# Projection weights loaded ahead of the gathers, their splitting placed between the first tiles, residual additions placed behind the norm

### What is the reference?

```python
w = weights[conditions]                      # 32 matrices of 32 x 32, one per batch
hid = jnp.einsum('bct,bcd->bdt', x, w)
h = hid * lax.rsqrt(mean(hid * hid) + EPS) * ln1_w
q, k, v = h @ Wq.T, h @ Wk.T, h @ Wv.T       # 16 heads of 16, causal attention follows
...
x = x + hid + mlp_out                        # then layer 2: adapters, 16 experts (top 4), shared expert
```

### Which lines change?

SyncE no longer waits for the second gather before it issues the three weight loads, which now follow the loads of x. ScalarE and VectorE split the weights between the squares and the block diagonals of tiles 0 to 3, with the norm's `root(0)` and `mean_square(0)` behind them. VectorE adds tiles 1 to 3 to the residual behind the first norm and the last block diagonals. TensorE multiplies tile 4 behind the turn of the first half instead of ahead of it.

```diff
             sp.dma_start(res[:, 4:8, :], xt[:, 4:8, :]).then_inc(ld_x[1], 16)
 
-            sp.wait_ge(gathered[1], 16)
             for i, n in enumerate(("WqT", "WkT", "WvT")):
                 sp.dma_start(wqkv[:, i], halves(n)).then_inc(ld_wqkv, 16)
...
-            def square_hid(h):
-                for i in range(4 * h, 4 * h + 4):
+            def square_hid(h, a=0, b=4):
+                for i in range(4 * h + a, 4 * h + b):
...
-            square_hid(0)
+            square_hid(0, 0, 2)
+            qkv_high(0)
+            square_hid(0, 2, 3)
+            qkv_high(1)
+            square_hid(0, 3, 4)
             root(0)
-            qkv_high(0)
-            qkv_high(1)
             keep_hT(0)
...
-            for i in range(5):
-                on_batches(i)
-                if i >= 2:
-                    add_hid(i - 2)
...
+            for i in range(3):
+                on_batches(i)
+            add_hid(0)
+            dve.wait_ge(ld_norm, 16)
+            qkv_low(0)
+            on_batches(3)
+            qkv_low(1)
             mean_square(0)
             normalize(0)
-            for i in range(5, TILES):
+            for i in range(4, TILES):
                 on_batches(i)
-            add_hid(3)
-            dve.wait_ge(ld_norm, 16)
-            qkv_low(0)
-            qkv_low(1)
+            for i in range(1, 4):
+                add_hid(i)
             low_hT(0)
             mean_square(1)
             normalize(1)
...
-            for i in range(5):
+            for i in range(4):
                 gathered_hid(i)
...
             turn_hid(0)
-            for i in range(5, TILES):
+            for i in range(4, TILES):
                 gathered_hid(i)
             pe.wait_ge(cond_ready, 6)
             pe.wait_ge(res_added, 4)
```

### What did one profiled run look like?

How to read it: one execution, slowest core, us unless ns; L and a number is a source line. 1 busy time by engine, 2 the same in 40 slices (tenths; PEclk the granted TensorE clock), 3 DMA queues, 4 the chain that set the end, 5 groups by cost and what they waited for, 6 DMA issues and landing times.

```text
span 359.1 us, 6372 instructions
## 1 busy us (share of the span) xinstructions
PE 302.0 (84%) x1969; PEld 251.7 (70%) x1969; DVE 240.5 (67%) x657; ACT 200.9 (56%) x431; POOL 151.8 (42%) x120
## 2 busy tenths in 40 slices
PE   0699999888979999988899998369999999989600
PEld 0378655445547988978678888159999999989500
DVE  2498678889566467652697899937667676667325
ACT  1456778597565444235656594626666666656400
POOL 7600015136300044000037777605677777767710
PEclk9999999999989999999999999559999999999955
DMA  4399999000369300030024349325888888879597
GB/s 143 99 329 281 281 287 323 1 2 2 117 194 394 116 2 1 6 84 0 3 74 136 129 140 316 139 74 87 128 130 126 139 125 143 126 117 132 62 247 250
DMA packets 47131, 49.21 MB, mean 137 GB/s; under 512 B 5036, under 2 KB 45548, under 8 KB 47100
## 3 DMA queue, kind: packets, MB, share of 16 engines
q1 hardware_dynamic: 38540, 38.18, 34.9%
q0 software_dynamic: 8560, 10.64, 20.5%
HBM read 27.34 MB, written 21.47 MB: 136 GB/s over the span
## 4 chain that ended last, share of the span: by engine, by line
PE 42%; DVE 16%; DMA 13%; issue 10%; ACT 9%; POOL 8%; POOLq 0%; SPq 0%; DVEq 0%; ACTq 0%
PE bank L1293 32%; POOL slots_d L576 8%; DMA slot_rows<-slots_d 5%; DMA sum_d<-y,dest 3%; PE bank L1600 3%; DMA sums_in<-sum_d 2%; DVE kx L974 2%; DVE g_sb L1066 2%; ACT exd L664 2%; ACT up L652 1%; DMA wgath<-in_cond_w,cond_rows 1%; DMA slots_d<-rows,slot 1%; PE bank L1634 1%; PE bank L1635 1%; PE bank L1624 1%
## 5 line engine op out<-in xcount | busy, mean ns | idle before, releaser
L587 POOL DMA_INDIRECT sum_d<-y,dest x47 | 73.0, 1553 | 37.8 <-ACT y L850 15.3
L576 POOL DMA_INDIRECT slots_d<-rows,slot x32 | 36.1, 1128 | 11.7 <-issue 9.4
L1293 PE MATMUL bank<-e_gu_h,e_in_h 128*128 x94 | 35.2, 374 | 0.6 <-DVE e_in_l L1217 0.6
L528 POOL TENSOR_TENSOR ex<-ex,rtotal 128x512 f32<-128x512 f32 x8 | 8.4, 1048 | 56.3 <-DVE rtotal L995 56.3
L1293 PE MATMUL bank<-e_gu_h,e_in_l 128*128 x94 | 31.0, 330 | 0.0
L1293 PE MATMUL bank<-e_gu_l,e_in_h 128*128 x94 | 30.9, 329 | 0.0
L842 ACT ACTIVATE sil<-bank 128x176 f32<-128x176 f32 x47 | 14.9, 317 | 27.0 <-PE bank L1293 27.0
L1217 DVE TENSOR_TENSOR e_in_l<-bank,e_in_h 128x256 fp32r<-128x256 f32 x47 | 19.9, 423 | 13.7 <-ACT e_in_h L838 13.5
L1223 DVE TENSOR_TENSOR act<-sil,bank 128x128 f32<-128x128 f32 x47 | 13.5, 287 | 22.2 <-ACT sil L842 21.7
L850 ACT ACTIVATE y<-bank,wd 128x256 f32<-128x256 f32 x47 | 22.3, 474 | 8.7 <-PE bank L1635 8.7
L1600 PE MATMUL bank<-consts,slot_rows 128*128 128x128 f32 x94 | 19.2, 289 | 4.0 <-DMA slot_rows<-slots_d 4.0
(11 more groups left out here) (275 smaller groups left out, 1018.6 us busy)
## 6 DMA issues: line engine op xcount, KB each, us to landing
slot_rows<-slots_d SPq DMA_DIRECT2D x47, 132.5 KB
e_gu<-in_e_gu SPq DMA_DIRECT2D x8, 704.0 KB, 10.3
slots_d<-fill SPq DMA_DIRECT2D x5, 1060.0 KB, 13.5
sum_d<-fill SPq DMA_DIRECT2D x3, 1152.0 KB, 14.4
dnA<-in_e_dn SPq DMA_DIRECT2D x2, 1024.0 KB, 8.4
sums_in<-sum_d SPq DMA_DIRECT2D x2, 1024.0 KB, 7.5
sgu<-in_s_gu SPq DMA_DIRECT2D x10, 128.0 KB, 2.3
res<-in_x SPq DMA_DIRECT2D x2, 512.0 KB, 4.0
```

What stands on the lines that cost most here:

```text
L576: pool.indirect_dma_start(slots_d, bass.IndirectOffsetOnAxis(slot[:, i * TOPK + k:i * TOPK + k + 1], 0), rows[:, i, :], None, bounds_check ...
L587: pool.indirect_dma_start(sum_d[s % SUMS], bass.IndirectOffsetOnAxis(dest[:, s:s + 1], 0), y[:, s % RING, :], None, bounds_check=TOK + P - ...
L1293: ins = MM(out, a_, b_, start=start and j == 0, stop=stop and j == len(parts) - 1, **kw)
```

### How fast was the old version?

| | |
|---|---|
| time, median of 3 runs | 362.04 us (359.43 to 363.3) |
| the profiled execution's own time | 360.9 us |
| its span in the profile | 359.1 us |
| TensorE busy | 302.0 us (84%) |
| VectorE busy | 240.5 us (67%) |
| ScalarE busy | 200.9 us (56%) |
| GpSimd busy | 151.8 us (42%) |
| TensorE busy from 0 to 9, 9 to 18 and 18 to 26.8 us | 0.38, 6.30, 8.66 us |
| DMA engines' share in the same stretches | 0.49, 0.32, 0.97 |

### Faster or slower?

Slower: a run takes 1.2% more time than it did.

The changed kernel took 364.90 us (363.37 to 367.91, 4 runs) against 361.51 us for the kernel before (359.43 to 363.3, 4 runs). The ratio is 1.0124 with a 95% interval of 1.0070 to 1.0177, which is 2.5 to 6.4 us slower. Some executions fall into a slower state; every ratio here compares the fast ones alone and is not the quotient of the medians. The profiled execution took 363.91 us with a span of 362.1 us; before, the span was 359.1 us.

What follows compares the result with a forecast made beforehand. The prediction took the front's chain from gathers through the first norm to qk(0,1) as binding: norm 0 to 1 us later plus 0.7 us behind it, about 1 us, giving 362.8 us, between 360.0 and 365.6 us 8 times in 10.

Steps and rivals of the forecast that it cites:

- no visible change: Whole kernel: likeliest 362.8 us, within 1% of before at chance 0.83, as earlier runs spread over 3.9 us.
- which chain, and the sign: First 27 us: waits run from the gathers through the first half's norm to qk(0,1); about 1 us later, passed on.
- the fourth product behind the turn: TensorE ahead of the warm-up and qk(0,1): four products of about 0.78 us instead of three (2.33 us), costing 0.7 us.
- the size of the first norm's delay: Front up to the first norm: block diagonal of tile 3 at about 13.7 to 14.7 us against 13.68, norm 0 to 1 us later.
- the first gathers wait about 1 us for the weights: Front: 768 KB of weights directly follow x, so the first gathers wait as gather 3 did, about 1 us.
- a sum of separate terms: Front to qk(0,1): first norm 0 to 1 us later, plus 0.7 us behind it, about 1 us of 362.
- A saving that did not come: VectorE between norm and low hT: 1.85 us become about 1.3 us, one more wbd and two additions of about 0.33 us.

### Why the prediction of no visible change was wrong

The forecast was 362.8 us, about 1 us over before and most likely within 1%; the kernel became 1.24% slower (95% interval 0.70% to 1.77%).

**The main cause.** The split of the projection weights stands between the first four tiles, on the chain that sets the first norm, so a late first gather is no longer caught up but passed on. With the split alone put back behind the norm, and the early loads, late additions and tile 4 behind the turn kept, the mean square of the first half started at 15.04 us instead of 17.84, `qk(0,1)` at 22.36 us instead of 25.32, and the time was 1.0034 of before instead of 1.0124. Of the 2.96 us at `qk(0,1)`, 0.57 are a first gather that landed that much earlier in that run; 2.39 are the split. The times alone do not rank the parts: with tile 4 alone put back ahead of the turn the time was 1.0039 of before, about as low, though `qk(0,1)` then still started at 23.86 us. The ranking rests on the profiles.

**Right: which chain, and the sign.** The forecast read that the front is a chain from the gathers through the first norm to `qk(0,1)`, that the split would delay the block diagonal of tile 3, and that the delay would be passed on. It was: 2.86 us at `qk(0,1)`, 2.9 us at the `woa` products at 101.5 us, 3.0 us at the end of the span.

**Right: the fourth product behind the turn.** It was put at 0.7 us. From mean square to `qk(0,1)` it is 7.48 us instead of 6.66, so 0.82 us; with tile 4 alone put back ahead of the turn it is 6.54 us, so 0.94 us; with tile 4 alone moved in the kernel before it is 7.17 us, so 0.51 us.

**Wrong: the size of the first norm's delay.** The step was that the first gathers wait about 1 us for the weights, so that the block diagonal of tile 3 comes at 13.7 to 14.7 us and the first norm is 0 to 1 us later. The gather of tile 0 took 5.42 us and its block diagonal started at 10.92 us instead of 8.23, a wait of 2.69 us (2.1 to 2.2 us in the four other kernels with early loads). From there the squares, a high part and a low part took 4.82 us to the block diagonal of tile 3, which started at 15.74 us; the mean square was 2.04 us late. With a wait of 1 us the same links would have put that block diagonal at about 14.1 us (an estimate from these numbers), inside the forecast. So the order on the engines was read about right, and the mis-sized term is the gather's wait. It was sized by the gather of tile 3, which had taken 3.94 us beside the same weights. In the changed kernel the weights stood behind 1 MB of x that was still being loaded; that this made the wait longer is argued, since no run varies it.

**Wrong: a sum of separate terms.** The forecast added a late gather and an order on the engines as if each had its own price. They have not. The early loads alone, in the kernel before, delayed the first block diagonal by 2.11 us, and yet the mean square came at 15.03 us, no later than the 15.80 us of before (time 0.9962 of before, interval 0.9922 to 1.0003): tiles 1 to 3 caught up, as their gathers were there. The new order with the loads late took 1.0109 of before: the first block diagonal was on time at 8.34 us, but the split waited for the weights until 14.12 us and the mean square came at 18.27 us. The split costs on either side, because the parts are links of the chain: with only the block diagonal of tile 3 moved ahead of the low parts the mean square still came at 16.38 us, behind two high parts of 0.83 us and a low part of 1.02 us.

**A saving that did not come.** The forecast listed 1.85 us of low weights behind the norm, replaced by about 1.3 us of other work on VectorE, and rightly left the gain out of its sum. By its own parts the other work is 0.95 us and not 1.3: one block diagonal of 0.29 us and two additions of 0.33 us. VectorE did gain: from mean square to the end of the low half of hT it took 5.30 us instead of 6.30. The last two steps of it in the changed kernel (timeline, 0 to 27 us):

```profile
20.88 1.08 DVE L918 TENSOR_TENSOR res<-bank,res 128x256 f32<-128x256 f32 x3
...
21.87 1.27 DVE L933 TENSOR_TENSOR hT_l<-bank,hT_h 128x512 fp32r<-128x512 f32 x2
```

But VectorE was done at 23.14 us and `qk(0,1)` started at 25.32 us, where TensorE arrived without a pause. So TensorE was the limit there, and the late additions, done by 22 us, cost nothing at `qk(0,1)`. Before, too, `qk(0,1)` at 22.46 us was only 0.36 us behind VectorE's end at 22.10 us and followed TensorE's warm-up without a pause. TensorE was slow in this stretch: its four products took 3.15 us, at the lower of its two clock levels up to 23.3 us (shown below). With the split behind the norm it did the same four products in 1.91 us, at the higher level, and then waited 1.03 us for VectorE. The forecast did not ask which of the two engines would be last, or at which clock.

**What stays open.** The times put the change at 2.5 to 6.4 us and the front at 3.0 us; whether the rest of the interval holds a further loss in later stages is not settled. A single profile cannot say: the kernel with the split behind the norm had a span of 362.5 us, 3.4 us over before, although its `woa` products started at 98.7 us, 0.1 us from those of before. So the later stages differ by up to 3 us from one profile to another, and that the delay at the end of the span is again 3.0 us may be partly luck. The late additions were not undone alone; what is said of them is read from the profiles.

### What carries over to other kernels?

Work moved into an engine's idle time is free only if nothing behind it in that engine's order is on the chain: here parts of 0.8 to 1.0 us on two engines stood ahead of the last square and the last block diagonal, and the norm came over 2 us later. A load that is moved forward has to be judged together with the first consumer that waits in order behind it; alone it cost nothing here, and the instructions that wait for it did. And before counting time taken off one engine, look at when the others arrive at the same join: TensorE was already as late as VectorE, by 22.46 us against 22.10.

### What did the runs show of the hardware that was not expected?

**Gathers behind loads.** In all five kernels with early loads the first gather landed 4.83 to 5.42 us after its issue at 5.48 us; in the three kernels in which the loads wait for the second gather its block diagonal started 2.75 to 2.90 us after the issue. And in the changed kernel the block diagonals of tiles 0, 1 and 2 ran back to back from 10.92 us although their gathers had been issued 1.3 to 1.5 us apart. The DMA engines' share in the changed kernel, by stretches of 1 us (busy us and instructions of each engine, granted clock, DMA share, GB/s):

```profile
8.00:9.00 1.00, 0.00 (x0) 0.00 (x0) 0.00 (x0) 0.00 (x0) 0.70 (x2) 1.00 1.08 379
9.00:10.00 1.00, 0.00 (x0) 0.00 (x0) 0.00 (x0) 0.00 (x0) 0.69 (x2) 1.00 0.60 204
10.00:11.00 1.00, 0.00 (x0) 0.00 (x0) 0.08 (x1) 0.00 (x0) 0.70 (x2) 1.00 0.11 31
```

The DMA issues of the same kernel, 0 to 20 us (KB, us to landing):

```profile
wqkv<-in_WvT SPq DMA_DIRECT2D x1, 256.0 KB, 5.7
```

The last weight load, issued at 5.02 us, landed at about 10.7 us, and the gather 0.2 us later, though the DMA engines' share had by then fallen to 0.11. In the four other kernels with early loads the gather also landed about 0.2 us behind the last weight load. The Trainium skill, "DMA: Bandwidth & Descriptors", section "Queues, rings and completion order", says that each DMA engine takes turns between the queue rows it has work for, packet by packet. By that alone a small gather issued at 5.48 us would be expected to pass between the packets of the weights; this trace has it land only with them, and no run here shows why.

**TensorE's products.** The four products behind the turn took 3.15 us in the changed kernel and 1.91 us with the split behind the norm. The single matmul records, from the view of the products' line (min/median/max ns, first and last start us): first the changed kernel, then the one with the split behind the norm, then the changed kernel with the weight loads back behind the second gather, in two stretches:

```profile
L1303 PE MATMUL bank<-res,wbd x5: 634/634/634, 20.8 to 22.5; 128*128 128x256 f32 x5
L1301 PE MATMUL bank<-res,wbd x8: 379/379/402, 17.7 to 19.2; 128*128 128x256 f32 x8
L1304 PE MATMUL bank<-res,wbd x3: 634/634/634, 21.2 to 22.1; 128*128 128x256 f32 x3
L1304 PE MATMUL bank<-res,wbd x6: 379/380/634, 22.1 to 23.4; 128*128 128x256 f32 x6
```

The last of these kernels shows the granted clock beside them (stretch, busy us and instructions of each engine, granted clock, DMA share, GB/s):

```profile
16.00:22.00 6.00, 3.75 (x12) 2.73 (x13) 4.80 (x16) 1.45 (x6) 0.29 (x1) 0.50 0.59 193
23.00:26.00 3.00, 3.00 (x15) 1.89 (x14) 1.55 (x5) 2.74 (x10) 0.00 (x0) 1.00 1.00 375
```

At 0.50 (1.2 GHz) a record took 634 ns, at 1.00 (2.4 GHz) about 380 ns. There TensorE had stood idle for 4.24 us, up to 16.51 us, when the clock was at 0.50, and it had worked from 19.46 us on when the clock rose at 22.6 us. For the changed kernel this view gives 1.00 throughout, but it counts time for which the trace holds no clock record as 1.00, and the first record of that trace, at 1.00, begins at 23.3 us; the records of 634 ns lie ahead of it. With the split behind the norm the first record, at 1.00, begins at 15.0 us, ahead of all four products. The level ahead of a first record is read from these durations and not recorded. The two kernels differ in what TensorE had done before: the first had stood idle for 1.86 us ahead of tile 3 and 1.74 us ahead of the turn, the second had worked from 10.74 us without a gap for 3.75 us and stood idle once, for 1.74 us. The Trainium skill, "TensorE: Matmul & The Clock Gate", part 1, says that the array runs at half rate until activity releases it. These traces agree in kind: 634 ns a record at the lower level, about 380 ns at the higher one.
